# Probabilities turned by VectorE in 32x32 blocks and carried across partitions by transfers, with the weighted sum taken one pair later

## The diff under test

VectorE transposes the probabilities in blocks of 32x32 from `Pn` into `turned` (one instruction a batch, 128x1024 elements). A block stays in its 32 partitions that way, so 16 transfers a pair of 64 KB each, from on-chip memory to on-chip memory, carry the groups of 32 partitions to where the contraction needs them in `PT`. The sixteen TensorE transposes a pair and the VectorE copies out of the banks go away, for all pairs but the last, which keeps the old way. `attend` of pair p-1 stands in the step of pair p after the second `keys`, and its `out_move` after the division of the first batch. GpSimd waits for the second VectorE transpose where it waited for `ptdiag`.

```diff
@@ -106,9 +106,11 @@
         oT = R.put("oT", [P, G, T, NB])
         kt_at = R.at
         kT = R.put("kT", [P, G, 2, S])
+
+        turned = R.put("turned", [P, 8, 2, HG, T])
         p_at = R.at = kt_at + 4 * G * TOK + 128
         Pn = R.put("Pn", [P, 2, HG, S])
-        PT = R.put("PT", [P, 2, 2, BANK])
+        PT = R.put("PT", [P, 2, G, 2, HG, T])
         m_at = R.at
         relbias = R.put("relbias", [P, HG, S])
         biasmask = R.put("biasmask", [P, 2, HG, S])
@@ -207,6 +209,7 @@
             sem(n) for n in ("s_filled", "s_biased", "max_made", "exp_done", "rs_made", "norm_done"))
         pt_filled, pt_made, ptdiag_made, o_filled, otail_made, o_moved = (
             sem(n) for n in ("pt_filled", "pt_made", "ptdiag_made", "o_filled", "otail_made", "o_moved"))
+        p_turned, pt_in = sem("p_turned"), sem("pt_in")
         qs_made, bm_made, mask_read, maskf_made = (
             sem(n) for n in ("qs_made", "bm_made", "mask_read", "maskf_made"))
         ln_step, ln_var, ln_std, xh_made = (sem(n) for n in ("ln_step", "ln_var", "ln_std", "xh_made"))
@@ -257,6 +260,17 @@
             def load_ctx(q):
                 sp.dma_start(ctxs[:], ctx_in[bass.ds(q, 1)].rearrange("o p m s -> (o p) m s")).then_inc(ctx_in_s, 16)
 
+            def move_probs(p):
+
+                wait_alone(sp, p_turned, 2 * p + 2)
+                if not (isinstance(p, int) and p == 0):
+                    wait_alone(sp, o_filled, p)
+                for kq in range(4):
+                    for g in range(G):
+                        src = turned[g * Q32:(g + 1) * Q32].rearrange("p (c k) b r t -> p k c (b r t)", c=2)[:, kq]
+                        sp.dma_start(PT[kq * Q32:(kq + 1) * Q32, :, g].rearrange("p c b r t -> p c (b r t)"), src
+                                     ).then_inc(pt_in, 16)
+
             def load_mask(q):
                 sp.dma_start(masku[:], mask[bass.ds(q, 1)].rearrange("o p b s -> (o p) b s")).then_inc(mask_in, 16)
 
@@ -295,13 +309,15 @@
                 if mask_more:
                     wait_alone(sp, mask_read, p + 2)
                     load_mask(p + 2)
+                move_probs(p)
                 wait_alone(sp, scanned, p + 1)
                 load_scan(p + 1)
                 if ctx_more:
                     wait_alone(sp, cx_lo, p + 2)
                     load_ctx(p + 3)
 
-            with sp.Fori(0, NPAIR - 3) as p:
+            step(0, True)
+            with sp.Fori(1, NPAIR - 3) as p:
                 step(p, True)
             step(NPAIR - 3, False)
             wait_alone(sp, v_filled, 4 * (NPAIR - 1))
@@ -407,7 +423,7 @@
                 if not before:
 
                     wait_alone(pool, s_biased, 8 * q)
-                    wait_alone(pool, ptdiag_made, q)
+                    wait_alone(pool, p_turned, 2 * q)
                 for b in range(2):
                     pool.tensor_tensor(biasmask[:, b], relbias[:],
                                        maskf[:, b].unsqueeze(1).to_broadcast([P, HG, S]), ALU.add
@@ -501,9 +517,8 @@
                 if b == 0:
                     pe.wait_ge(k_made, 4 * p + 4)
                     pe.wait_ge(qs_made, p + 1)
-                    if not (isinstance(p, int) and p == 0):
-                        pe.wait_ge(pt_made, 4 * p)
-                        pe.wait_ge(o_moved, p)
+                    if not (isinstance(p, int) and p < 2):
+                        pe.wait_ge(o_moved, p - 1)
                 elif at == 4:
                     pe.wait_ge(s_biased, 8 * p + 4)
                 else:
@@ -518,19 +533,21 @@
 
             def probs_turn(p, n):
                 b, c = divmod(n, 2)
-                if n == 0:
-                    pe.wait_ge(s_biased, 8 * p + 8)
                 if c == 0:
                     pe.wait_ge(norm_done, 2 * p + b + 1)
                 for r in range(HG):
                     ins = pe.transpose(bank[4 + n][:, r * P:(r + 1) * P], Pn[:, b, r, c * P:(c + 1) * P], ident[:])
                 ins.then_inc(pt_filled, 1)
 
-            def attend(p, par):
+            def attend(p, par, biased=None):
 
                 pe.wait_ge(ptdiag_made, p + 1)
-                pe.wait_ge(pt_made, 4 * p + 4)
                 pe.wait_ge(v_made, 4 * p + 4)
+                if biased is None:
+                    pe.wait_ge(pt_made, 4)
+                else:
+                    pe.wait_ge(pt_in, 256 * p + 256)
+                    pe.wait_ge(s_biased, biased)
                 pe.sem_inc(passed, 1)
                 tail4 = bank[4][:, 2 * G * T:4 * G * T].rearrange("p (b g t) -> p b g t", b=2, g=G)
                 for g in range(G):
@@ -543,8 +560,7 @@
                             for r in range(HG):
                                 h = g * HG + r
                                 ins = pe.matmul(bank[4][r * HD:(r + 1) * HD, (b * G + g) * T:(b * G + g + 1) * T],
-                                                V[:, par, 2 * b + c, h * HD:(h + 1) * HD],
-                                                PT[:, b, c, (r * G + g) * T:(r * G + g + 1) * T],
+                                                V[:, par, 2 * b + c, h * HD:(h + 1) * HD], PT[:, c, g, b, r, :],
                                                 start=c == 0, stop=c == 1, skip_group_check=True)
                 ins.then_inc(o_filled, 1)
 
@@ -553,17 +569,13 @@
                 scores(p, 0)
                 keys(q, 0, 1 - par)
                 scores(p, 1)
-                for g in range(1, G):
-                    keys(q, g, 1 - par)
-                probs_turn(p, 0)
-                probs_turn(p, 1)
-                values(q, 0, 1 - par)
-                probs_turn(p, 2)
-                probs_turn(p, 3)
-                values(q, 1, 1 - par)
-                attend(p, par)
-                values(q, 2, 1 - par)
-                values(q, 3, 1 - par)
+                keys(q, 1, 1 - par)
+                if not (isinstance(p, int) and p == 0):
+                    attend(p - 1, 1 - par, 8 * p + 8)
+                keys(q, 2, 1 - par)
+                keys(q, 3, 1 - par)
+                for i in range(4):
+                    values(q, i, 1 - par)
 
             def turn_x(n):
                 half, k = divmod(n, DC)
@@ -649,7 +661,7 @@
             scores(last, 0)
             scores(last, 1, 0)
             pe.wait_ge(vq_in, 32)
-            pe.wait_ge(s_biased, 8 * last + 4)
+            attend(last - 1, 0, 8 * last + 4)
             for g in range(G):
                 cols = slice(g * P, (g + 1) * P)
                 for k in range(DC):
@@ -660,6 +672,7 @@
             pe.wait_ge(s_biased, 8 * NPAIR)
             for g in range(G):
                 pe.matmul(bank[g][:], mbd[:, g, :], owT[:, g, :], start=True, stop=True).then_inc(w2_filled, 1)
+            pe.wait_ge(o_moved, last)
             for n in range(4):
                 probs_turn(last, n)
             pe.wait_ge(wtop_made, 1)
@@ -1187,8 +1200,14 @@
                 ins.then_inc(norm_done, 1)
 
             def probs_out(p, n):
-                dve.wait_ge(pt_filled, 4 * p + n + 1)
-                dve.tensor_copy(PT[:, n // 2, n % 2, :], bank[4 + n][:]).then_inc(pt_made, 1)
+                dve.wait_ge(pt_filled, n + 1)
+                dve.tensor_copy(PT[:, n % 2, :, n // 2].rearrange("p g r t -> p r g t"),
+                                bank[4 + n][:].rearrange("p (r g t) -> p r g t", r=HG, g=G)).then_inc(pt_made, 1)
+
+            def probs_turned(p, b):
+                dve.wait_ge(norm_done, 2 * p + b + 1)
+                dve.transpose(turned[:, :, b].rearrange("p k r t -> p r k t"),
+                              Pn[:, b, :, 0:SF].rearrange("p r (k s) -> p r k s", k=8)).then_inc(p_turned, 1)
 
             def tail_diag(p):
                 dve.wait_ge(norm_done, 2 * p + 2)
@@ -1216,21 +1235,25 @@
                 dve.tensor_reduce(wmax[:, bass.ds(p, 1)], w_scan[:], AX.X, ALU.max,
                                   apply_absolute_value=True).then_inc(scanned, 1)
 
-            def step(p):
+            def step(p, first=False):
                 bias_in_(p, 0)
                 maxes(p, 0)
                 bias_in_(p, 1)
                 maxes(p, 1)
                 norm(p, 0)
+                if not first:
+                    dve.wait_ge(pt_in, 256 * p)
+                probs_turned(p, 0)
+                if not first:
+                    out_move(p - 1, p)
                 norm(p, 1)
                 tail_diag(p)
-                for n in range(4):
-                    probs_out(p, n)
+                probs_turned(p, 1)
                 scan(p)
-                out_move(p, p + 1)
 
             dve.wait_ge(vt_made, 1)
-            with dve.Fori(0, NPAIR - 1) as p:
+            step(0, True)
+            with dve.Fori(1, NPAIR - 1) as p:
                 step(p)
             last = NPAIR - 1
             scan(last)
@@ -1240,6 +1263,7 @@
             maxes(last, 0)
             bias_in_(last, 1, 0)
             maxes(last, 1)
+            out_move(last - 1, last)
             dve.wait_ge(m_filled, 1)
```

## The program it belongs to

```python
q = (query @ Wq.T + bq).reshape(B, T, N_HEADS, HEAD_DIM).transpose(0, 2, 1, 3)
k = (key @ Wk.T + bk).reshape(B, S, N_HEADS, HEAD_DIM).transpose(0, 2, 1, 3)
v = (value @ Wv.T + bv).reshape(B, S, N_HEADS, HEAD_DIM).transpose(0, 2, 1, 3)
scores = jnp.einsum('bhtd,bhsd->bhts', q, k) * scale
scores = scores + _relative_bias(rel_emb, T, S)
scores = jnp.where(attn_mask, scores, -jnp.inf)
weights = jax.nn.softmax(scores, axis=-1)
out = jnp.einsum('bhts,bhsd->bhtd', weights, v)
```

## Baseline

| what | value |
|---|---|
| time, median of 3 runs (lowest to highest) | 754.6 us (753.36 to 754.62) |
| the profiled execution: its time, its span | 755.01 us, 753.0 us |
| granted TensorE clock, mean over the span | 0.997 of full speed |
| busy: PE, PEld, DVE, ACT, POOL | 731.1, 556.1, 409.5, 327.0, 246.8 us |
| chain that ended last, by engine | PE 94%, DVE 2%, ACT 2%, issue 1% |
| the same chain by line: L476 (three-pass products), L526 (transposes) | 69%, 4% |
| L526 matmuls with `ident`, 256 of them | 33.0 us busy |
| L1191 VectorE copies to `PT`, 64 of 128x512 | 41.0 us busy, 684 ns each |
| transfers, busy share of 16 engines, queue q1 | 23.1% |
| `ctxs` load, 1024 KB, from issue to landing | 4.8 us median |
| `w_scan` load, 576 KB, from issue to landing | 3.7 us median |
| weight loads of `attend` of one pair in the loop, and the start of those that follow | 328.54 us, 330.22 us |

### Profiler output for the unedited kernel

How to read it: one execution, slowest core, us unless ns; L and a number is a source line. 1 busy time by engine, 2 the same in 40 slices (tenths; PEclk the granted TensorE clock), 3 DMA queues, 4 the chain that set the end, 5 groups by cost and what they waited for, 6 DMA issues and landing times.

```text
span 753.0 us, 17504 instructions
## 1 busy us (share of the span) xinstructions
PE 731.1 (97%) x7017; PEld 556.1 (74%) x7017; DVE 409.5 (54%) x832; ACT 327.0 (43%) x641; POOL 246.8 (33%) x195
## 2 busy tenths in 40 slices
PE   8999999999999999999999999799999999999996
PEld 7887687777787787788778778545765467888885
DVE  5725455445445436445445545638277886657554
ACT  5436145235235335325425523501556655445452
POOL 2622551451452353254155156300487000000000
PEclk9999999999999999999999999999999999999999
DMA  8440211220220220220221133000020025455431
GB/s 335 140 168 5 92 37 57 92 71 20 91 76 16 91 91 0 91 91 9 81 91 31 59 146 141 16 1 1 1 85 1 2 86 152 132 152 189 142 124 57
DMA packets 17957, 61.44 MB, mean 82 GB/s; under 512 B 2176, under 2 KB 4864, under 8 KB 14848
## 3 DMA queue, kind: packets, MB, share of 16 engines
q1 hardware_dynamic: 17200, 58.81, 23.1%
q10 hardware_dynamic: 720, 2.10, 0.7%
HBM read 58.80 MB, written 2.10 MB: 81 GB/s over the span
## 4 chain that ended last, share of the span: by engine, by line
PE 94%; DVE 2%; ACT 2%; issue 1%; POOL 0%; DVEq 0%; POOLq 0%; ACTq 0%
PE bank L476 69%; PE bank L692 4%; PE bank L526 4%; PE bank L752 3%; PE bank L515 3%; PE bank L545 2%; PE bank L538 1%; PE bank L740 1%; PE bank L728 1%; PE bank L724 1%; PE bank L595 1%; ACT pbd L1002 1%; PE bank L656 1%; PE bank L627 0%; PE bank L662 0%
## 5 line engine op out<-in xcount | busy, mean ns | idle before, releaser
L476 PE MATMUL bank<-wvT,ctxT 128*128 128x512 f32 x768 | 188.1, 397 | 2.8 <-issue 2.8
L476 PE MATMUL bank<-ctxT,wkT 128*128 128x512 f32 x768 | 184.0, 395 | 0.0
L476 PEld LDWEIGHTS bank<-ctxT,wkT 128*128 128x128 f32 x768 | 141.9, 188 | 41.3 <-issue 12.4
L476 PEld LDWEIGHTS bank<-wvT,ctxT 128*128 128x128 f32 x768 | 140.6, 188 | 32.1 <-issue 3.7
L412 POOL TENSOR_TENSOR biasmask<-relbias,maskf 128x1028 f32<-128x1028 f32 x32 | 70.2, 2221 | 128.6 <-DVE ptdiag L1195 127.3
L870 ACT COPY V<-bank 128x512 f32<-128x512 f32 x64 | 37.6, 587 | 167.5 <-PE bank L476 167.3
L1174 DVE TENSOR_TENSOR Pn<-bank,biasmask 128x257 f32<-128x257 f32 x128 | 45.5, 419 | 98.1 <-PE bank L515 98.1
L476 PE MATMUL bank<-xn3T,wT 128*128 128x512 f32 x384 | 93.8, 396 | 1.4 <-DVE wT L1305 0.9
L476 PEld LDWEIGHTS bank<-xn3T,wT 128*128 128x128 f32 x384 | 71.8, 188 | 20.0 <-DVE wT L1305 1.7
L384 POOL TENSOR_TENSOR ctxT<-ctxs,ctxT 128x2048 fp32r<-128x2048 f32 x15 | 69.3, 4620 | 9.6 <-ACT qT L904 9.6
L865 ACT ACTIVATE kT<-bank,biases 128x512 f32<-128x512 f32 x64 | 44.0, 689 | 58.8 <-PE bank L515 31.2
(11 more groups left out here) (147 smaller groups left out, 922.4 us busy)
## 6 DMA issues: line engine op xcount, KB each, us to landing
ctxs<-in_ctx SPq DMA_DIRECT2D x15, 1024.0 KB, 4.8
w_int<-in_ffn_w SPq DMA_DIRECT2D x24, 512.0 KB, 3.7
w_scan<-in_ffn_w SPq DMA_DIRECT2D x16, 576.0 KB, 3.7
w_int<-in_ffn_w SPq DMA_DIRECT2D x24, 256.0 KB, 2.6
xres<-in_x_bt SPq DMA_DIRECT2D x2, 1024.0 KB, 12.2
xres<-in_x_tb SPq DMA_DIRECT2D x1, 2048.0 KB, 8.7
masku<-in_mask SPq DMA_DIRECT2D x16, 64.2 KB, 4.1
wk_s<-in_wk SPq DMA_DIRECT2D x4, 256.0 KB, 5.3
```

Of the source, the lines that this page charges most:

```text
L476: ins = pe.matmul(dst, lhs(a), rhs(b), start=first and n == 0, stop=last and n == len(passes) - 1)
```

## Forecast, written ahead of the run

The prediction took TensorE to set the pace where the change acts: 754.6 us, less 31.7 for transposes and the first step's attend, plus 4 for GpSimd and 3 behind the last step, gives 730 us, with 720 to 744 for 8 in 10.

## Timing with the edit

Change in run time: -2.2%.

The changed kernel takes 737.63 us (median of 4 runs, 736.63 to 738.28), the kernel before 754.26 us beside it: a ratio of 0.978 (95% interval 0.9763 to 0.9797), 16.6 us faster. The spans of the two profiled executions, 753.0 and 736.4 us, differ by the same 16.6 us.

What follows compares the result with a forecast made beforehand.

Steps and rivals of the forecast that it cites:

- what is given back behind the loop: Behind the last loop step: the scan load queued behind sixteen transfers plus VectorE's move of the output, 3 us.
- The main cause: Loop steps: two blocks of eight transposes leave TensorE's path, 1.98 us a step, 29.7 us over 15 steps.
- The first step, which has no attend: First loop step: attend's absence saves about 2.0 us on TensorE, including the gap ahead of it.
- GpSimd, which starts after VectorE's second transpose: Loop steps: GpSimd's work ends at 26.0 us, next first keys wants its low half at 25.9; charged 0.3 a step, 4 us.
- VectorE's transposes: Loop steps: about 1.3 us each, for twice the elements of the 0.71 us one; copies go, VectorE has room.
- The transfers arrive 13 us after the second transpose: Loop steps: sixteen issues take about 9 us, landing some 4 us; attend leaves about 15 us.
- The way that would have made it slower: Loop transfers: at 20 us TensorE waits some 5 us each step, time about 795 us; slower overall given 0.14.
- Attend of the pair before moves to where TensorE waits for the softmax anyway: Behind the last loop step: the first step's missing attend, about 2.0 us, lands where TensorE waits for the softmax.

## Review

### Why the prediction was right on the gain of the loop and short on what is given back

The forecast was 730 us, between 720 and 744; measured were 737.63 us. The direction and the mechanism were right: TensorE set the pace of the loop, and the loop became 29.2 us shorter. One term was too small by some 10 us: what is given back behind the loop is 12.9 us and not 3. So the gain was 16.6 us and not 24.6, and the time lies inside a range wide enough for that miss.

- *The main cause: TensorE sets the pace of the loop, and the change takes sixteen transposes a step from it.* Right. A step went from 27.28 to 25.45 us, and the stretch of the fifteen loop steps from 412.6 to 383.4. With sixteen transposes that nobody waits for put back on TensorE, all else left as changed, the step was 27.26 us again and the kernel took 760.5 us. The term was 1.98 us a step and measured 1.83. The first step, which has no attend, was to give another 2.0 us: it took 23.51 us, 1.94 less than the others.
- *GpSimd, which starts after VectorE's second transpose, costs 0.3 us a step (4 us).* It cost nothing: it ended 0.33 us ahead of the keys that need its result. Together with the term before, the loop was forecast to give 27.7 us (31.7 less 4) and gave 29.2: 2.5 us too much on the one side and 4 on the other, which partly cancel by luck.
- *VectorE's transposes take about 1.3 us and fit in its idle time.* Right: 1.24 us, and VectorE still stands idle for 8.5 us ahead of a step's first bias.
- *The transfers arrive 13 us after the second transpose, where attend leaves 15; at 20 us the kernel would lose.* The way that would have made it slower did not come. (Its price is rough: 5 us in each of the fourteen steps that hold an attend, on top of 730, are 800 us and not 795.) Sixteen issues took 10.2 us (0.64 us each, for 0.56 forecast), and each transfer landed 2.0 us after its issue began, for 4 forecast: 11.8 us from the end of the transpose (304.93 us) to the last landing (316.72). Attend asked for it 4.2 us later still. The Trainium skill (DMA: Bandwidth & Descriptors, Anatomy of one DMA) states a fixed cost of about 2 us a transfer for those that GpSimd issues; the 2.0 us of these 64 KB, issued by SyncE and counted from the start of the issue, are of the same size. It also says (Issuing engines are not separate DMA queues) that the time to initiate a transfer "is usually small relative to the DMA itself". Here it is not small: an issue takes 0.64 us of the 2.0, and sixteen in a row put the start of the last one 9.6 us behind the first, which sets when the probabilities arrive.
- *Behind the last loop step the delayed scan load and the move of the output cost 3 us.* This is the term that was mis-sized: the hand-over, from the last pair's scores to the first weight load of the output projection, grew by 11.5 us (18.6 to 30.1), and what follows by 1.4. Seven of the 11.5 are the load for VectorE's last scan. Its issue stands behind sixteen issues of 0.64 us on the same engine, and VectorE's program has the scan ahead of the last pair's bias, so the bias started 7.86 us after its scores and not 0.90. The forecast saw the queue and not the length of the wait that it makes.
- *Attend of the pair before moves to where TensorE waits for the softmax anyway, so it is free.* Wrong in part. TensorE waits there only until the bias of the last pair's first batch; from then on its own work sets the stretch up to the last pair's transposes, and attend stood in it with 2.74 us, ahead of the product of `vw` and `qw`. 1.06 us of these, and 1.12 us of the product, came from the clock: after 8.4 idle us the granted clock was 0.50 of full speed. The Trainium skill (TensorE: Matmul & The Clock Gate, What's actually happening) says that the throttled state is the default and activity releases it; the windows agree, 0.50 in attend and 0.76 in the product behind it, against 1.00 for the same work where no such gap stood ahead of it.

Two edits show that the loss at the hand-over is these two things. With the scan load issued ahead of the transfers in the last loop step, the kernel took 734.6 us, attend then being held until the transfers landed; with attend moved behind the product alone, 736.9, which the runs do not tell apart from 737.6; with both, 727.5 us, and the hand-over was 20.4 us long instead of 30.1. Of the 1.8 us that remain over the 18.6 of before, attend accounts for 0.8, since the rest of its 1.68 us fills a gap behind the product; 0.7 lie in the last pair's own attend, which the change leaves in place and which had a longer stop and a lower clock there. The 1.4 us behind the projection's start were not tested; 0.8 of them had gathered by the first output of the projection, whose first 5.07 us had a granted clock of 0.51 (0.66 before).

### What to carry to other kernels

When work is moved from the engine that sets the pace to transfers, add up the issues as well as the bytes, and look at what else stands behind them in the same program: a load needed once, at the end of a loop, can wait for all of them. A pipelined loop moves its last stage into the code behind the loop; that stage has to be placed there anew, where the engines' order is another, and a stretch that was full before is no free place. A gap on TensorE can be paid a second time: here 8.4 us of idleness cost another 2.2 us, by a lower clock on the work that followed.

### What the runs showed of the hardware

- Carrying 1 MB between partitions on the chip by sixteen transfers takes 11.6 us from the start of the first issue (the last issue starts 9.6 us after the first and lands 2.0 us after its start), where one load of 1 MB from memory outside lands 4.8 to 5.7 us after its issue (medians before and after). Sixteen issues one behind the other are 9.6 of the 11.6 us.
- In the last loop step one of the sixteen issues lasted 1.32 us instead of 0.60 in the changed kernel, 1.92 in the one with attend behind the product; in the changed kernel's first and third step one lasted 1.44 and 1.57. The cause was not looked for.
- TensorE stopped for 1.65 to 2.0 us inside attend, or in the values behind it, in two loop steps of either kernel (the first and fourth before, the third and the last after), and for 2.0 to 2.5 us in the last pair's attend, with no engine named as the releaser. In the loop these stops stand in other steps in each kernel, and such a step is 1.5 to 1.9 us longer than the others; what ends them stays open.
